# Attention in a small vision tower: exponentials moved behind the copies on ScalarE, normalisation moved ahead of the maximum on VectorE

**Trace summary.** The page is one execution under the profiler, slowest core; times in us unless marked ns, Lnnn a source line. Parts: engine busy times, 40 slices in busy tenths (PEclk is TensorE's granted clock), DMA queues, the critical chain, the costliest instruction groups (busy, mean ns, idle before and its releaser), DMA issues.

```text
span 391.9 us, 7395 instructions
## 1 busy us (share of the span) xinstructions
PE 357.8 (91%) x2563; PEld 303.7 (77%) x2563; DVE 233.4 (60%) x695; ACT 173.3 (44%) x463; POOL 146.4 (37%) x130
## 2 busy tenths in 40 slices
PE   0996897989999999999999998999999999999994
PEld 0653666757877887787668776899999999999994
DVE  1700377997597578758866879923274565565520
ACT  1145136687578758767853441101332232232221
POOL 7777301344356224100003025630535635536224
PEclk9998899999999999999998999999999999999999
DMA  7980000000536200000000001256547367474022
GB/s 199 355 310 5 3 1 2 1 2 10 150 140 225 117 0 0 0 3 1 2 0 2 1 13 68 93 147 222 185 114 239 105 219 229 102 229 86 7 20 26
DMA packets 14829, 35.57 MB, mean 91 GB/s; under 512 B 3729, under 2 KB 10369, under 8 KB 13521
## 3 DMA queue, kind: packets, MB, share of 16 engines
q1 hardware_dynamic: 8656, 24.73, 18.8%
q0 software_dynamic: 6144, 10.48, 10.7%
HBM read 27.48 MB, written 7.75 MB: 90 GB/s over the span
## 4 chain that ended last, share of the span: by engine, by line
PE 67%; DVE 16%; POOL 9%; issue 6%; DMA 1%; ACT 1%; DVEq 0%; POOLq 0%; ACTq 0%
POOL g L390 8%; PE bank L1038 7%; PE bank L525 7%; PE bank L529 5%; PE bank L526 5%; PE bank L528 5%; PE bank L527 5%; PE bank L744 5%; PE bank L716 4%; PE bank L951 4%; PE bank L728 4%; PE bank L849 4%; PE bank L1042 2%; DVE negmax L1422 2%; DVE wins L1652 2%
## 5 line engine op out<-in xcount | busy, mean ns | idle before, releaser
L1236 ACT ACTIVATE gate<-bank 128x320 f32<-128x320 f32 (+1 forms) x60 | 28.0, 469 | 68.3 <-PE bank L529 68.3
L1555 DVE TENSOR_TENSOR he<-gate,bank 128x320 f32<-128x320 f32 x48 | 23.4, 488 | 49.5 <-PE bank L529 49.5
L490 POOL DMA_INDIRECT out_tokens<-ye,wn x24 | 37.7, 1570 | 27.3 <-DVE ye L1692 9.5
L1155 ACT ACTIVATE prob<-bank,negmax 128x256 f32<-128x256 f32 x96 | 44.5, 472 | 5.9 <-DVE negmax L1422 5.8
L1422 DVE TENSOR_REDUCE negmax<-bank 128x2 f32<-128x512 f32 x48 | 32.8, 685 | 15.1 <-PE bank L716 14.9
L390 POOL DMA_INDIRECT g<-in_x,idx_s x32 | 31.4, 982 | 10.3 <-issue 9.4
L500 POOL TENSOR_SCALAR we<-raw 128x3072 fp32r<-128x3072 f32 x6 | 16.5, 2753 | 49.7 <-PE bank L529 43.5
L1038 PE MATMUL bank<-w2e,he 128*128 128x192 f32 x192 | 33.3, 330 | 0.0
L1430 DVE TENSOR_SCALAR prob<-prob,rinv 128x256 f32<-128x256 f32 x96 | 31.1, 366 | 1.7
L1038 PEld LDWEIGHTS bank<-w2e,he 128*128 128x128 f32 x192 | 31.0, 190 | 0.9
L525 PE MATMUL bank<-xd_hi,we 128*128 128x320 f32 x96 | 30.7, 320 | 0.5 <-DVE h L1625 0.5
(11 more groups left out here) (246 smaller groups left out, 881.7 us busy)
## 6 DMA issues: line engine op xcount, KB each, us to landing
raw<-in_w SPq DMA_DIRECT2D x8, 1536.0 KB, 7.1
w2e<-in_w SPq DMA_DIRECT2D x6, 576.0 KB, 6.6
slots_in<-empty POOLq DMA_DIRECT2D x4, 645.0 KB, 3.5
xd<-slots_in SPq DMA_DIRECT2D x8, 258.0 KB, 6.5
raw<-in_w POOLq DMA_DIRECT2D x4, 384.0 KB, 3.9
w2e<-in_wqkv SPq DMA_DIRECT2D x1, 1152.0 KB, 6.5
wq_rest<-in_wqkv SPq DMA_DIRECT2D x1, 1152.0 KB, 9.0
w2e<-in_w POOLq DMA_DIRECT2D x2, 576.0 KB, 5.6
```

Source lines behind the costliest of these rows:

```text
L1155: last = fn(prob[:, at, half], bank[:, at, half * TOK:(half + 1) * TOK], ACT.Exp, bias=negmax[:, at, half:half + 1], accum_out=rowsum[:, a ...
```

**Starting point.**

| | before |
|---|---|
| median of 3 runs | 392.2 us (392.15 to 393.56) |
| profiled execution, its own time | 393.83 us |
| its span in the profile | 391.9 us |
| TensorE busy | 357.8 us, 91% |
| VectorE busy | 233.4 us, 60% |
| ScalarE busy | 173.3 us, 44% |
| GpSimd busy | 146.4 us, 37% |
| 125 to 150 us: TensorE, VectorE, ScalarE busy | 25.00, 16.84, 17.10 us |
| 150 to 175 us: the same | 24.56, 17.38, 19.64 us |
| 175 to 200 us: the same | 23.53, 19.74, 17.67 us |

**Computes.**

```python
def _L0_attn_ref(x, W_qkv, W_out):
    DIM = 192; NUM_HEADS = 12; DIM_HEAD = 64
    SCALE = 1.0 / DIM_HEAD ** 0.5
    B, T, _ = x.shape
    qkv = (x @ W_qkv.T).reshape(B, T, 3, NUM_HEADS, DIM_HEAD)
    q, k, v = (qkv[:, :, i].transpose(0, 2, 1, 3) for i in range(3))
    logits = jnp.einsum('bhtd,bhsd->bhts', q, k) / SCALE
    att = jax.nn.softmax(logits, axis=-1)
    o = jnp.einsum('bhts,bhsd->bhtd', att, v)
    cat = o.transpose(0, 2, 1, 3).reshape(B, T, NUM_HEADS * DIM_HEAD)
    return cat @ W_out.T

h = tok(x)
h = h + attn(layernorm(h))
h = h + ffn(layernorm(h))
```

**Change tried.** On ScalarE, at each head but the last ones of the last image, the exponentials go behind the copy of the projection, the copy of the turned probabilities, the copy of x at head 5 and the first copy of v at head 3. The second copy of v and the copy of the output stay behind them. On VectorE, at even heads from 2 on (in the last image at heads 2 and 4 alone), the normalisation of the next head goes ahead of the maximum. Nothing else is changed: TensorE's program and the amount of work are the same.

```diff
@@ ScalarE, image(b, last), within: for hd in range(HEADS)
                         (copy_k if hd % 2 else copy_q)(b, AHEAD + hd // 2)
                     elif hd > 2 * AHEAD and not last:
                         (copy_q if hd % 2 else copy_k)(b + 1, (hd - 2 * AHEAD - 1) // 2)
-                    if 0 < hd < HEADS - 2:
+                    if last and 2 * AHEAD <= hd < HEADS - 2:
                         exps(b, hd + 2)
-                    elif hd and not last:
-                        exps(b + 1, hd + 2 - HEADS)
                     if hd > HEADS - 4 and last:
                         copy_x2(hd - (HEADS - 3))
                     if hd:
...
                         copy_x(b + 1)
                     if hd == 3:
                         copy_v(4 * b + 3, 1, 0, 7)
+                    if 0 < hd < HEADS - 2 and not (last and hd >= 2 * AHEAD):
+                        exps(b, hd + 2)
+                    elif hd >= HEADS - 2 and not last:
+                        exps(b + 1, hd + 2 - HEADS)
                     if hd == 4:
                         copy_v(4 * b + 4, 1, 1, 6)
                     if hd >= 2 and hd % 2 == 0:
@@ VectorE, image(b, last, first)
                 for hd in range(HEADS):
+                    norm_first = hd and hd % 2 == 0 and not (last and hd >= 2 * AHEAD)
+                    if norm_first:
+                        head_norm(b, hd + 1)
                     if 0 < hd < HEADS - 2:
                         head_max(b, hd + 2)
                     elif hd and not last:
...
                     if hd == 2 * AHEAD and not last:
                         rest_x(b + 1)
                     tick(2)
-                    if 0 < hd < HEADS - 1:
+                    if 0 < hd < HEADS - 1 and not norm_first:
                         head_norm(b, hd + 1)
-                    elif hd and not last:
+                    elif hd == HEADS - 1 and not last:
                         head_norm(b + 1, 0)
                     tick(1)
```

**Predicted.** The prediction took TensorE to bound the attention stage, so only its waits count: 4.5 us at head 6 plus smaller ones, 5.8 us lost, less about 1 us given back, for 397.0 us, range 391.5 to 400.5.

**Outcome.** Slower: a run takes 1.5% more time than it did.

| | before | after |
|---|---|---|
| median | 392.29 us (392.15 to 393.56, 4 runs) | 397.83 us (397.65 to 400.82, 4 runs) |
| profiled execution, its own time | 393.83 us | 397.77 us |
| its span | 391.9 us | 395.9 us |
| TensorE busy | 357.8 us | 356.2 us |
| ScalarE busy | 173.3 us | 176.4 us |

The ratio is 1.0152, with a 95% interval of 1.01 to 1.0204: slower by 5.5 us. Beside a later set of runs of the kernel before it was 1.0143 (1.0117 to 1.0169).

What follows compares the result with a forecast made beforehand.

Steps and rivals of the forecast that it cites:

- TensorE is the limit there: Attention stage: TensorE mostly follows its own program; largest recorded wait 4.2 us for q's low part, so little to win.
- The wait at head 6: Head 6: late exponentials delay normalisation, maximum and low part of x; projection starts 1.5 us later, 4.5 us over three images.
- At other heads TensorE's own work covers most of the delay: Heads 4, 10, before 2: about 1 us of work covers it; head 8 loses 0.3 us per image, plus 0.4 us once.
- About 1 us given back: Attention: earlier copies of the turned probabilities and less of the supposed 1.4 us waits may return 1 us.
- The sum: Whole kernel: 5.8 us lost, perhaps 1 us given back, for 397.0 us; slower given 0.68.
- The strongest other side: Attention: early copies and normalisation remove all 4.2 us of waits, nothing replaces them, 388.5 us; faster overall given 0.2.

**Why the prediction was right.**

The change made the kernel slower, 392.29 to 397.83 us, where 397.0 us (391.5 to 400.5) was predicted. The main cause, shown by the runs: at head 6 of the first three images VectorE now normalises before it takes the maximum and writes the low part of x (the next image's input, which is kept as a high and a low part), and this normalisation waits for exponentials that ScalarE now does behind two copies at head 5. TensorE's next projection needs that low part and sits idle for 1.7 us each time, 5.1 us in three images; before, its list of waits has no such line. Putting the exponentials of head 5 alone back ahead of the copies brought the changed kernel to 393.66 us beside 393.24 us for the kernel before, which can't be told apart.

- **TensorE is the limit there, so the time moves by what it waits.** Right. Between the first low part of x and the end of attention its busy time stayed at 133 us, and its idle time grew from 6.89 to 11.95 us.
- **The wait at head 6, 1.5 us an image, 4.5 us in all.** Right in mechanism, a little small: 1.71 us and 5.1 us. The prediction laid the durations of single instructions end to end from the start of the copy of turned probabilities: the projection would start 4.15 us behind it. In the trace of the changed kernel the copy starts at 155.75 and the projection at 159.94, 4.19 us. The wait came out longer because TensorE was ready earlier, at 159.94 - 1.71 = 158.23, 2.48 us behind that copy, where the prediction had taken 154.87 - 152.25 = 2.62 us from the trace before.
- **At other heads TensorE's own work covers most of the delay; 0.3 us an image at head 8 and 0.4 us once in the first image, 1.3 us in all.** The 0.4 us is there: at head 3 of the first image the wait for the low part of q rose from 0.60 to 0.97 us. Behind head 8, the projection of head 9 now waits for the low part of k, which it did not before: 0.27 and 0.24 us in the second and third image, as counted, but 1.15 us in the first. That is 1.66 us, where 0.9 us was predicted.
- **About 1 us given back.** The size was too small, and one of its two sources was misread. The prediction took three of the six waits for the low part of q to be near 1.4 us; they are 1.44, 1.15, 0.60, 0.46, 0.25 and 0.24 us, and the one of 1.44 us stayed, at 1.45. At head 8 of the three images the waits of 1.15, 0.25 and 0.24 us fell to 0.41 us and nothing, and the one of 0.46 us at head 5 of the first image vanished: 1.69 us. The other source held: three waits for the copy of the turned probabilities, 0.57 us in all, are gone. Much of what head 8 gave back came again at head 9: the two together waited 1.64 us before and 2.07 us after.
- **The sum.** 5.14 + 1.66 + 0.37 - 1.69 - 0.57 = 4.9 us, where 4.5 + 0.9 + 0.4 - 1.0 = 4.8 us was predicted, and the medians are 5.5 us apart. Losses and gains were both larger than predicted, 7.2 us against 5.8 and 2.3 us against 1.0; that they cancel so nearly is luck.
- **The strongest other side, all of the 4.2 us won and nothing lost.** It did not come, and neither half has it (the prediction put it at 388.5 us; 392.2 - 4.2 is 388.0, and both lie below its own range): with VectorE's order alone the kernel took 394.97 us, with ScalarE's alone 392.91 us, beside 393.24 us. By the ratios the halves alone add to 0.3%, and the two together cost 1.5%. Each move has room by itself: late exponentials are harmless while nothing urgent stands behind them, and a normalisation in front costs little while its input is ready.
- **What the prediction had no term for: TensorE's clock.** In both profiles of the changed kernel it stayed at 1.00 behind all three of these waits. With the two moves at heads 5 and 6 made alone in the kernel before, the three waits, 5.2 us in all, were each followed by a stretch of 2 us at 0.50, and the kernel took 401.53 us, 8.17 us more than the kernel before, where the whole change took 5.35 us more beside the same runs. The prediction came out near the measured time partly because the clock did not fall there, which is luck too.

**What to carry to other kernels.**

On an engine that takes its program in order, as VectorE does in these traces (its maximum stood 1.9 us behind a waiting normalisation, with the scores ready), moving an instruction to the front also puts all that stands behind it under that instruction's wait; look up when its input arrives in the new order, not in the old one. Two moves on two engines have to be traced together along one chain (copies, exponentials, normalisation, maximum, low part of x, projection), since each alone can be within the slack. A single urgent consumer, here the first projection of the next image, can be the whole loss: restoring one head of twelve on one engine recovered it.

**What the runs showed of the hardware.**

The same wait can cost twice. In the changed kernel, and in the kernel before with the two moves made at heads 5 and 6 alone, TensorE sat for about 1.7 us before the same projection. In the first the granted clock stayed at 1.00 from 160 to 168 us; in the second it was 0.53 and 0.62 in the two stretches of 2 us behind the third wait, and the same four transposes took 1.09 us instead of 0.60, the twelve scores matmuls 1.65 us instead of 0.98.

The timeline of the changed kernel, behind the wait in the third image:

```profile
160.61 0.60 PE L728 MATMUL bank<-ident,prob 128*128 128x128 f32 x4
...
161.14 0.98 PE L716 MATMUL bank<-ks,qs 64*128 64x256 f32 x12
```

And the same work in the kernel with heads 5 and 6 alone:

```profile
162.21 1.09 PE L728 MATMUL bank<-ident,prob 128*128 128x128 f32 x4
...
163.23 1.65 PE L716 MATMUL bank<-ks,qs 64*128 64x256 f32 x12
```

The lower mean clock held in all five runs of that kernel: it was 0.964 to 0.977, against 0.979 to 0.989 for the whole change beside it. The whole change is not free of it: in the first set one of its four runs took 400.82 us at a mean clock of 0.973. Why one order keeps the clock and the other loses it, with waits of the same length, stays open. The Trainium skill, "TensorE: Matmul & The Clock Gate", Part 1, describes a clock gate that lets through all pulses of a 2.4 GHz clock or half of them, which is 1.2 GHz; the trace agrees on the two levels, with 1.00 in most windows and 0.50 in the window from 163 to 165 us of that kernel.
